# Writing out the loop over expert tiles in an attention and mixture-of-experts kernel

## The edit

The loop becomes a Python loop: all 39 tiles are written out in the instruction streams of the four engines, and the tile's number is a constant. The branches on the loop's register go. The indirect DMAs take their row numbers from a column of the table, where before POOL copied that column to a tile of its own. On PE the branch on whether the tile is used stays for tiles 32 to 38 only (`N_ASSIGN // P` is 32). The branches on an expert's first tile stay.

```diff
             def gather(t, n):
-                pool.tensor_copy(gather_row[n][:, :], slot_tok[:, bass.ds(t, 1)]).then_inc(S["rows_read"], 1)
-                pool.wait_ge(S["rows_read"], times(t + 1))
                 pool.wait_ge(S["xT_lo_done"], times(t - 2))
                 pool.nop().then_inc(S["pool_waited"], 1)
-                pool.indirect_dma_start(xg[n][:, :], None, xn_rows[0:N_TOK + P, :], bass.IndirectOffsetOnAxis(gather_row[n][:, :], 0),
+                pool.indirect_dma_start(xg[n][:, :], None, xn_rows[0:N_TOK + P, :],
+                                        bass.IndirectOffsetOnAxis(slot_tok[:, t:t + 1], 0),
...
             def add(t, n, turn):
-                earlier_adds = pool.value_load(tile_tab[0:1, 5, bass.ds(t, 1)], min_val=0,
-                                               max_val=N_SLOT_TILE // UNROLL * 16)
-                pool.wait_ge(L[f"added{(n + UNROLL - 1) % UNROLL}"], earlier_adds)
-                pool.wait_ge(L[f"added{(n + 1) % UNROLL}"], (turn + n // 2) * 16)
+                if t > USED_TILES:
+                    earlier_adds = pool.value_load(tile_tab[0:1, 5, t:t + 1], min_val=0,
+                                                   max_val=N_SLOT_TILE // UNROLL * 16)
+                else:
+                    earlier_adds = (t + 2) // UNROLL * 16
+                if t > 0:
+                    pool.wait_ge(L[f"added{(n + UNROLL - 1) % UNROLL}"], earlier_adds)
+                if t > 1:
+                    pool.wait_ge(L[f"added{(n + 1) % UNROLL}"], (turn + n // 2) * 16)
                 pool.nop().then_inc(S["adds_landed"], 1)
-                pool.tensor_copy(add_row[n][:, :], slot_add[:, bass.ds(t, 1)]).then_inc(S["pool_link"], 1)
-                pool.wait_ge(S["pool_link"], times(t + 21))
                 pool.wait_ge(S["y_done"], times(t + 1))
...
-                is_first = pool.value_load(tile_tab[0:1, 2, bass.ds(t, 1)], min_val=0, max_val=1)
+                is_first = pool.value_load(tile_tab[0:1, 2, t:t + 1], min_val=0, max_val=1)
...
-            with pool.Fori(0, N_SLOT_TILE // UNROLL) as i:
+            for i in range(N_SLOT_TILE // UNROLL):
...
-            with act.Fori(0, N_SLOT_TILE // UNROLL) as i:
+            for i in range(N_SLOT_TILE // UNROLL):
...
-            with dve.Fori(0, N_SLOT_TILE // UNROLL) as i:
+            for i in range(N_SLOT_TILE // UNROLL):
...
-                with pe.If(used > 0):
+                if t < N_ASSIGN // P:
                     chunks(range(NF))
-                with pe.Else():
-                    chunks(range(NF - 1, NF))
+                else:
+                    with pe.If(used > 0):
+                        chunks(range(NF))
+                    with pe.Else():
+                        chunks(range(NF - 1, NF))
...
-            with pe.Fori(0, N_SLOT_TILE // UNROLL) as i:
+            for i in range(N_SLOT_TILE // UNROLL):
...
-                    with pe.If(used > 0):
+                    if t < N_ASSIGN // P:
                         up(t, n, slot, True)
-                    with pe.Else():
-                        up(t, n, slot, False)
+                    else:
+                        with pe.If(used > 0):
+                            up(t, n, slot, True)
+                        with pe.Else():
+                            up(t, n, slot, False)
```

More of the change, by code:

```diff
@@ L190, in attention_and_experts @@
         place["at"] = max(place["at"], behind_tables)
-        gather_row = [table(f"gather_row{n}", 1, dt=I32) for n in range(UNROLL)]
-        add_row = [table(f"add_row{n}", 1, dt=I32) for n in range(UNROLL)]
         xg = [table(f"xg{n}", D + E) for n in range(UNROLL)]
@@ L221, in attention_and_experts @@
                      "gate_link", "gates_done", "slot_vals_done", "first_split",
-                     "rows_read", "adds_landed", "pool_waited"]
+                     "adds_landed", "pool_waited"]
         SP_SEMS = ["sp_waited"]
@@ L241, in landed @@
             return count * 16 + BASE
-        def within(value, low, high):
-            return nc.s_assert_within(value, low, high, skip_runtime_bounds_check_because=
-                                      "the If around it leaves the loop's register in this range")
         def last_of_tile(s, lag):
@@ L573, in gather @@
             def gather(t, n):
-                pool.tensor_copy(gather_row[n][:, :], slot_tok[:, bass.ds(t, 1)]).then_inc(S["rows_read"], 1)
-                pool.wait_ge(S["rows_read"], times(t + 1))
                 pool.wait_ge(S["xT_lo_done"], times(t - 2))
                 pool.nop().then_inc(S["pool_waited"], 1)
-                pool.indirect_dma_start(xg[n][:, :], None, xn_rows[0:N_TOK + P, :], bass.IndirectOffsetOnAxis(gather_row[n][:, :], 0),
+                pool.indirect_dma_start(xg[n][:, :], None, xn_rows[0:N_TOK + P, :],
+                                        bass.IndirectOffsetOnAxis(slot_tok[:, t:t + 1], 0),
                                         bounds_check=N_TOK + P - 1).then_inc(L[f"xg{n}"], 16)
             def add(t, n, turn):
-                earlier_adds = pool.value_load(tile_tab[0:1, 5, bass.ds(t, 1)], min_val=0,
-                                               max_val=N_SLOT_TILE // UNROLL * 16)
-                pool.wait_ge(L[f"added{(n + UNROLL - 1) % UNROLL}"], earlier_adds)
-                pool.wait_ge(L[f"added{(n + 1) % UNROLL}"], (turn + n // 2) * 16)
+                if t > USED_TILES:
[7 more added lines that the diff above has]
+                    pool.wait_ge(L[f"added{(n + 1) % UNROLL}"], (turn + n // 2) * 16)
                 pool.nop().then_inc(S["adds_landed"], 1)
-                pool.tensor_copy(add_row[n][:, :], slot_add[:, bass.ds(t, 1)]).then_inc(S["pool_link"], 1)
-                pool.wait_ge(S["pool_link"], times(t + 21))
                 pool.wait_ge(S["y_done"], times(t + 1))
                 pool.nop().then_inc(S["pool_waited"], 1)
-                pool.indirect_dma_start(out, bass.IndirectOffsetOnAxis(add_row[n][:, :], 0), y_out[n][:, :], None,
+                pool.indirect_dma_start(out, bass.IndirectOffsetOnAxis(slot_add[:, t:t + 1], 0), y_out[n][:, :], None,
                                         bounds_check=N_TOK + PAD_ROWS - 1, compute_op=ALU.add)\
@@ L598, in convert @@
             def convert(t, m):
-                is_first = pool.value_load(tile_tab[0:1, 2, bass.ds(t, 1)], min_val=0, max_val=1)
+                is_first = pool.value_load(tile_tab[0:1, 2, t:t + 1], min_val=0, max_val=1)
                 with pool.If(is_first > 0):
-                    expert = pool.value_load(tile_tab[0:1, 0, bass.ds(t, 1)], min_val=0, max_val=E - 2)
-                    to = pool.value_load(tile_tab[0:1, 3, bass.ds(t, 1)], min_val=0, max_val=1)
+                    expert = pool.value_load(tile_tab[0:1, 0, t:t + 1], min_val=0, max_val=E - 2)
+                    to = pool.value_load(tile_tab[0:1, 3, t:t + 1], min_val=0, max_val=1)
                     if m == 2:
@@ L619, in _ @@
                         convert(t + 1, 0)
-                        with pool.If(i < N_SLOT_TILE // UNROLL - 1):
-                            gather(within(t + UNROLL + 1, UNROLL + 1, N_SLOT_TILE - 1), n + 1)
+                        if i < N_SLOT_TILE // UNROLL - 1:
+                            gather(t + UNROLL + 1, n + 1)
                         convert(t + 1, 2)
                     else:
[L624 to L629, removed]
+                        if i < N_SLOT_TILE // UNROLL - 1:
+                            convert(t + 1, 0)
+                        if i < N_SLOT_TILE // UNROLL - 2:
+                            gather(t + UNROLL + 1, 0)
+                        if i < N_SLOT_TILE // UNROLL - 1:
+                            convert(t + 1, 2)
                     add(t, n, i)
@@ L711, in y_low @@
                 act.wait_ge(S["y_done"], times(t))
-                act.activation(y_small[:, :], ps_out[:, D:2 * D], ACT.Copy, scale=slot_gate[:, bass.ds(t, 1)])\
+                act.activation(y_small[:, :], ps_out[:, D:2 * D], ACT.Copy, scale=slot_gate[:, t:t + 1])\
                     .then_inc(S["y_small_done"], 1)
             def convert(t, m):
-                is_first = act.value_load(tile_tab[0:1, 2, bass.ds(t, 1)], min_val=0, max_val=1)
+                is_first = act.value_load(tile_tab[0:1, 2, t:t + 1], min_val=0, max_val=1)
                 with act.If(is_first > 0):
-                    expert = act.value_load(tile_tab[0:1, 0, bass.ds(t, 1)], min_val=0, max_val=E - 2)
-                    to = act.value_load(tile_tab[0:1, 3, bass.ds(t, 1)], min_val=0, max_val=1)
+                    expert = act.value_load(tile_tab[0:1, 0, t:t + 1], min_val=0, max_val=E - 2)
+                    to = act.value_load(tile_tab[0:1, 3, t:t + 1], min_val=0, max_val=1)
                     if m < 2:
@@ L742, in _ @@
                     else:
-                        with act.If(i < N_SLOT_TILE // UNROLL - 1):
+                        if i < N_SLOT_TILE // UNROLL - 1:
                             x_hi(t + 1, 0)
@@ L746, in _ @@
```

(32 more changed lines are left out.)

## The program it belongs to

```python
def xattn(q, k, v, W_proj, b_proj):        # B, T, D = 8, 256, 256; 16 heads of 16; WINDOW = 64
    scores = jnp.einsum('bhqd,bhkd->bhqk', qh, kh) * scale
    scores = jnp.where(dist[None, None] > WINDOW, -jnp.inf, scores)
    y = jnp.einsum('bhqk,bhkd->bhqd', jax.nn.softmax(scores, axis=-1), vh)
    return y @ W_proj.T + b_proj

def ffn(x, Wg, W1, W3, W2):                # D, F, E, TOP_K = 256, 1024, 8, 2
    top_v, top_i = jax.lax.top_k(xf @ Wg, TOP_K)
    top_w = jax.nn.softmax(top_v, axis=-1)
    h1 = jnp.einsum('nd,edf->enf', xf, W1)
    h3 = jnp.einsum('nd,edf->enf', xf, W3)
    y = jnp.einsum('enf,efd->end', jax.nn.silu(h1) * h3, W2)
    ...
    return jnp.sum(sel * top_w[:, :, None], axis=1)

x = x + xattn(layernorm(x), ctx, ctx, W_proj, b_proj)
x = x + ffn(layernorm(x), Wg, W1, W3, W2)
```

## The kernel as it stood

| what | before |
|---|---|
| time, median of 3 | 600.3 us (600.24 to 602.12) |
| the profiled execution's own time | 604.64 us |
| its span | 603.0 us |
| mean granted PE clock | 0.967 |
| PE busy, share of the span | 524.2 us, 87% |
| DVE, ACT, POOL busy | 335.0, 333.5, 302.7 us |

### One profiled run, no edit

How to read it: one execution, slowest core, us unless ns; L and a number is a source line. 1 busy time by engine, 2 the same in 40 slices (tenths; PEclk the granted TensorE clock), 3 DMA queues, 4 the chain that set the end, 5 groups by cost and what they waited for, 6 DMA issues and landing times.

```text
span 603.0 us, 16488 instructions
## 1 busy us (share of the span) xinstructions
PE 524.2 (87%) x3930; PEld 434.8 (72%) x3931; DVE 335.0 (56%) x1153; ACT 333.5 (55%) x881; POOL 302.7 (50%) x335
## 2 busy tenths in 40 slices
PE   3788888888888247999999999999999999999981
PEld 2566676666676146888888888878888888888871
DVE  3688888888887782433535343353433443333342
ACT  1799999898897005344655544553634642434341
POOL 6447567566661124534656655454464464324212
PEclk9999999999999659999999999999999999999995
DMA  7731531332111150621446272162352112111112
GB/s 207 214 89 55 159 98 57 96 99 82 58 40 45 37 204 20 228 38 26 166 95 216 46 235 44 18 223 48 93 159 44 18 26 44 21 32 28 25 17 26
DMA packets 40027, 52.40 MB, mean 87 GB/s; under 512 B 5584, under 2 KB 34640, under 8 KB 39984
## 3 DMA queue, kind: packets, MB, share of 16 engines
q1 hardware_dynamic: 32496, 41.50, 21.8%
q0 software_dynamic: 7488, 10.39, 10.2%
HBM read 41.32 MB, written 10.56 MB: 86 GB/s over the span
## 4 chain that ended last, share of the span: by engine, by line
PE 59%; DVE 5%; issue 2%; ACT 0%; DVEq 0%; POOLq 0%; ACTq 0%
PE ps L1283 34%; PE ps L1297 12%; PE ps L1299 6%; PE ps L1341 5%; PE ps L1260 1%; DVE row_hot L977 1%; DVE hT L1068 0%; PE ps L1176 0%; POOLq L49 0%; DVE til_hot L971 0%; ACT y_small L712 0%; DVE upto L947 0%; DVEq L1013 0%; DVE row_f L975 0%; DVE y_out L1024 0%
## 5 line engine op out<-in xcount | busy, mean ns | idle before, releaser
L1283 PE MATMUL ps<-wts,xT 128*128 x896 | 215.2, 396 | 3.4 <-DVE xT L1018 2.3
L1283 PEld LDWEIGHTS ps<-wts,xT 128*128 128x128 f32 x896 | 166.6, 189 | 37.1 <-issue 4.3
L651 ACT ACTIVATE probs<-masked,neg_max 128x192 f32<-128x192 f32 x256 | 112.8, 445 | 6.1 <-DVE neg_max L802 6.1
L1297 PE MATMUL ps<-wts,hT 128*128 x298 | 110.4, 410 | 4.3 <-DVE hT L1068 4.3
L1053 DVE TENSOR_TENSOR hidden<-ps,gated 128x512 f32<-128x512 f32 x78 | 53.0, 689 | 103.8 <-PE ps L1283 63.0
L594 POOL DMA_INDIRECT out_dram<-y_out,add_row x39 | 62.5, 1603 | 89.6 <-DVE y_out L1024 68.6
L542 POOL TENSOR_TENSOR wts<-raw,wts 128x2048 f32 x14 | 64.5, 4606 | 40.7 <-DVE wts L1034 22.4
L1299 PE MATMUL ps<-wts,hT 128*128 x298 | 83.8, 281 | 0.0
L802 DVE CUSTOM_DVE_ANT_0 masked<-ps,mask 128x192 f32<-128x192 f32 x256 | 76.0, 352 | 7.0 <-PE ps L1108 4.3
L736 ACT ACTIVATE gated<-ps 128x512 f32<-128x512 f32 x78 | 46.0, 597 | 54.2 <-PE ps L1283 53.2
L1297 PEld LDWEIGHTS ps<-wts,hT 128*128 128x128 f32 x298 | 56.1, 188 | 17.2 <-issue 5.2
(11 more groups left out here) (159 smaller groups left out, 730.9 us busy)
## 6 DMA issues: line engine op xcount, KB each, us to landing
raw<-in_L_ffn_W_dram SPq DMA_DIRECT2D x24, 1024.0 KB, 5.2
v_in<-in_ctx_dram SPq DMA_DIRECT2D x16, 256.0 KB, 4.2
x_in<-in_x_dram SPq DMA_DIRECT2D x16, 128.0 KB, 2.1
k_in<-in_ctx_dram SPq DMA_DIRECT2D x16, 128.0 KB, 2.2
x_res<-in_x_dram SPq DMA_DIRECT2D x16, 128.0 KB, 2.8
out_dram<-x SPq DMA_DIRECT2D x16, 128.0 KB, 1.8
xn_rows_dram<-xn SPq DMA_DIRECT2D x16, 128.0 KB, 1.7
out_dram<-zero_rows SPq DMA_DIRECT2D x1, 896.0 KB, 6.0
```

The costliest lines, as they stand in the source:

```text
L651: ins = act.activation(probs[g][:, a // 2, :, a % 2, :], masked[g][:, a, :].rearrange("p (j c) -> p j c", j=3), ACT.Exp, scale=-1.0, bias= ...
L1283: ins = pe.matmul(ps_h[:, m, a, :], xT[n][:, x_part, c, :], w[:, part, c, HALF * a:HALF * a + HALF], start=first or not whole, stop=last)
L1297: pe.matmul(ps_out[:, :], hT[n][:, 0, c, :], w[:, c, :, :].rearrange("p a n -> p (a n)"), start=(c == cs[0]), stop=False)
```

## Measured

The edit saved 0.75% of the run time.

| what | before | after |
|---|---|---|
| time, median of 10 each, same comparison | 601.76 us (600.24 to 602.99) | 597.27 us (595.51 to 599.19) |
| ratio | | 0.9925, 95% interval 0.991 to 0.994 |
| the profiled execution's own time | 604.64 us | 597.72 us |
| its span | 603.0 us | 596.0 us |
| mean granted PE clock | 0.967 | 0.970 |

The kernel became faster by 4.5 us, 0.75%. Of the three runs that were known ahead of the prediction (median 600.3), two are the lowest of the ten.

What follows compares the result with a forecast made beforehand. PE was taken to set the time, leaving only its 9.0 us of idle moments in the loop to gain from: 1.1 + 0.7 + 0.4 = 2.2 us off 600.3, so 598.1 us, range 595.6 to 601.6 us.

Steps and rivals of the forecast that it cites:

- The middle of the loop can't get shorter: Mid-loop, PE is busy 50.00 of 50 us and every matmul stays, so those stretches can't get shorter.
- The copies of row numbers on POOL: In the loop, POOL's row copies were hidden already, each standing ahead of a wait for data; no gain counted.
- The two issue gaps: PE's gaps before L1283, after tiles where DVE came late; both expected to go, 1.1 us.
- The reason given: At the two gaps: DVE came late, PE's sequencer reached the turn's end late and its branches showed; 1.1 us.
- The loop's start: Two waits for xT, 2.3 us; without PE branches and with constants on DVE a third goes, 0.7 us.
- The end: Three hT waits at unused tiles, 4.3 us; PE branches and DVE table loads stay, loop register work goes: 0.4 us.
- Fetching the code, the way to the slower side: Remaining branches (first, unused tiles) jump to unfetched code; three 1.5 us fetches, two at the end: 602.6 us; slower 0.14.

## Review

### Why the prediction was right in its direction and its range, and half too small

The forecast was 598.1 us against a before of 600.3, a gain of 2.2 us; it had 595.6 to 601.6 us as range and 0.54 as the chance of faster by over 0.3%. Measured were 597.27 us against 601.76, a gain of 4.5 us, ratio 0.9925 (0.991 to 0.994). The time lies in the range and the direction is right, but the gain was twice as large, and the absolute time came as close as it did by luck, because the three runs known of the kernel before lay 1.5 us below its later median: the same gain taken off 601.76 us would have given 599.6 us.

**The main cause.** What went is not work but the engines' own bookkeeping (branches, the loop's turn, register sums, loads of table values) at the few places where PE, TensorE's matmul engine, had run out of matmuls that could hide it: at the loop's start, at two heads of a turn, and in the last tiles. From a mark that all traces share, DVE's last instruction before the pairs of token and expert are ranked, to the end the trace became 5.05 us shorter (397.62 to 392.57). With PE's loop alone written out it became 2.3 us shorter (395.30, ratio of the times 0.9963), with PE's and DVE's 4.6 us (393.06). For the latter the times show less, a ratio of 0.9952 with an interval of 0.9933 to 0.9971, which is 1.7 to 4.0 us and doesn't part it from PE alone; so DVE's share rests on one trace. The largest single piece is the clock of the second tile's up projection (`up`, the 24 matmuls by W1 and W3): those matmuls ran at a granted clock of 0.77 and took 7.30 us before, and at 1.00 in 5.73 us after, 1.56 us from one start to the next. That PE's idle time ahead of it lowered the clock is argued from eight traces and not shown by itself.

**The middle of the loop can't get shorter: right.** PE was busy for 50.00 of 50 us in the middle (250 to 300 and 500 to 550 us) before and after. The copies of row numbers on POOL (16.1 us of its busy time went) were expected to be hidden, and the trace agrees: with PE's and DVE's loops written out and POOL as it was, all but 0.5 us of the 5.05 us was there.

**The two issue gaps, 1.1 us expected: right in kind, too small.** These are PE's two idle moments ahead of the `up` of tiles 18 and 27, each at the head of a turn of the loop. The term took PE's idle time, 0.58 and 0.53 us. But the idle is counted from a modelled end: the transposes ahead of the gap are 1.03 us long and elsewhere the next matmul starts 0.79 us after their start, so 0.24 us of overlap was lost too. From start to start the two steps shrank by 10.20 - 9.34 = 0.86 and 10.14 - 9.33 = 0.81 us, and the whole stretch from tile 2 to tile 37 by 1.79 us. The reason given, that DVE's lateness uncovered PE's turn of the loop, was borne out: from the end of DVE's hidden values (silu(h1)*h3) of tile 17 to the next `up` it is 2.14 us in the kernel before and 2.15 us in the kernel after with PE alone back in its loop, and in the kernel before with PE alone written out the gaps were gone while DVE came exactly as late as before.

**The loop's start, 0.7 us expected: the step that failed.** The term took a third of PE's two waits for the transposed rows (xT). The handing over between the engines, from the mark to the second `up`, became shorter by 1.00 us (24.13 + 9.08 to 24.00 + 8.21). The two idle moments ahead of the first and second `up` fell by 0.48 us (1.53 + 0.77 to 1.31 + 0.51); the 1.3 us wait for the hidden values, which the prediction left as it was, fell to 0.6. And the prediction took the idle time for the whole cost: the 7.30 us of the `up` behind it stood on the chain beside 5.46 us for the later ones, and it didn't ask why. In eight traces PE's idle ahead of it was 1.93 to 2.04 us in the three with the low clock and 1.15 to 1.62 us in the five with the full one. The clock brought 1.56 us that no term of the sum had.

**The end, 0.4 us expected: about 0.7 us measured** (23.48 to 22.78 from the `up` of tile 37 on, each good to 0.05 us). With PE alone written out it was 23.17 us, so about 0.3 us are PE's; with PE and DVE written out it was 22.82 us, so nearly all the rest is DVE's. The step between the two tiles that are not used, 37 and 38, went from 6.10 to 5.84 us.

**Fetching the code, the way to the slower side, didn't show.** The prediction gave the jumps of the branches that stay some three fetches of 1.5 us each as a rival. The instruction packets rose from 43 to 93, and none of PE's waits from the first `up` on grew with them; the tiles at the end, whose branches jump, got shorter. By the Trainium skill (Runtime: NRT & Kernel Launch, Instruction fetch mechanics) straight code is fetched ahead while the engine executes, and a taken branch out of the fetched window stalls it. The first half agrees with this trace; no run here shows such a stall or the 1.5 us that the prediction gave it.

**Not seen ahead:** ACT loaded the silu table in each of the 13 turns (1.28 us each) and does so once now, before the first up. The 12 loads fewer are 15.4 us, and ACT's busy time fell by 13.0 us. With ACT alone back in its loop the second `up` came 0.41 us later and the stretch from tile 2 to tile 37 took the same time (328.13 beside 328.17 us), so the loads in it had been hidden.

### What to carry to other kernels

Where the engines keep PE fully fed, writing out a loop gained only where PE waited: look at the start, the end and the heads of a turn, and measure gaps from start to start, not by the idle column. A wait just ahead of matmuls can cost more than its length: if the same group of matmuls is longer there than later, and the granted clock of the stretch is lower, add that to what the wait is worth. When two profiled spans are compared, put a mark where the code parts, since part of the difference may stand ahead of it, here 1.95 of 7.0 us.

### What the runs showed of the hardware that wasn't expected

- The clock fell behind two short waits. With 2.04 us of idle in the 3.3 us ahead of it the second `up` ran at a mean granted clock of 0.77, after 5.8 us of nearly unbroken matmuls at 1.00; in the traces with 1.62 us of idle or less it stayed at 1.00. The clock was at 0.50 from 238.6 to 241.9 us and at 1.00 again from 242.0 us, still within the same `up`.
- The loop on ScalarE loaded the silu table again on each of its 13 turns, though nothing else in the loop loaded a table: 13 loads of 1283 ns, and one when written out.
- The first 200 us, with the same instructions, ended anywhere between 202.52 and 206.50 us in eight traces, while the 35 tiles behind it repeated within 0.01 us between two traces of the kernel before (329.96 and 329.95). In the first trace before, the permuted projection weights on ACT came 1.2 us later than after (11.5 and 10.3 us), which is part of it; the rest isn't explained.
